# Folded adaLN + FFN kernel: the first four blocks of G made side by side in four PSUM banks

## The edit

V's first part and the W blocks 0 to 3 (`wq`, a new input laid out by step of o) are loaded in six pairs of transfers, of 1, 1, 1, 1, 2 and 2 steps. For each piece TensorE adds that piece's matmuls to blocks 0 to 3, which stand in PSUM banks 4 to 7. Blocks 4 to 8 go on as before. `wq` lies where `vt2` will be, so `vt2` is loaded after block 3, and split beside blocks 4 to 7. A's transposed copy is split, and the mask's set-up runs, after block 3 instead of blocks 6 and 7. The warm-up has 19 transposes instead of 24.

```diff
+NQ = 4
+STEPS = [(0, 1), (1, 2), (2, 3), (3, 4), (4, 6), (6, 8)]
-WARM_UP = 24
+WARM_UP = 19
...
+        def w_count(q):
+            return q - NQ + 1
+        def bank_of(m):
+            return NQ + m if m < NQ else BANK_G[(m + 1) % 2]
...
-            def load_v1(p):
-                sp.dma_start(flat(vt1_raw[:, JP * p:JP * p + JP, :]), v1[p]).then_inc(v1_landed[p], 16)
+            def load_first(p):
+                j0, j1 = STEPS[p]
+                at = slice(j0 * HALF, j1 * HALF)
+                sp.dma_start(flat(vt1_raw[:, j0:j1, :]), v1[:, at]).then_inc(v1_landed[p], 16)
+                sp.dma_start(flat(wq_raw[:, j0:j1, :]), wq[:, at]).then_inc(wq_landed[p], 16)
...
+            for p in range(len(STEPS)):
+                load_first(p)
             load_w(4)
-            load_v2(1)
             load_w(5)
...
+            load_w(6)
+            load_w(7)
+            sp.wait_ge(g_ready, NQ)
+            for p in range(PIECES):
+                load_v2(p)
             load_w(8)
             load_w(9)
...
-            def split_v1(p):
+            def split_first(p):
+                j = slice(*STEPS[p])
                 act.wait_ge(v1_landed[p], 16)
-                j = slice(JP * p, JP * p + JP)
                 copy(vt1_hi[:, j, :], vt1_raw[:, j, :]).then_inc(v1_hi, 1)
+                act.wait_ge(wq_landed[p], 16)
+                copy(wq_hi[:, j, :], wq_raw[:, j, :]).then_inc(wq_hi_done, 1)
...
-                if 2 <= m < 2 + PIECES:
-                    split_v2(m - 2)
-                if m == 6:
+                if NQ <= m < NQ + PIECES:
+                    split_v2(m - NQ)
+                if m == 3:
...
-                if m == 7:
+                if m == 3:
                     set_up()
...
+            def first(m, left, j, right, start=False, stop=False):
+                return nc.tensor.matmul(ps[:, bank_of(m), :], left[:, j, m * P:(m + 1) * P], right[:, j, :],
+                                        start=start, stop=stop, skip_group_check=True)
+
+            pe.wait_ge(v1_hi, 1)
+            pe.wait_ge(wq_hi_done, 1)
+            for m in range(NQ):
+                first(m, wq_hi, 0, vt1_hi, start=True)
+            pe.wait_ge(v1_split, 1)
+            for m in range(NQ):
+                first(m, wq_hi, 0, vt1_lo)
+            pe.wait_ge(wq_split, 1)
+            for m in range(NQ):
+                first(m, wq_lo, 0, vt1_hi)
+            for p in range(1, len(STEPS)):
+                pe.wait_ge(v1_split, p + 1)
+                pe.wait_ge(wq_split, p + 1)
+                for m in range(NQ):
+                    for j in range(*STEPS[p]):
+                        first(m, wq_hi, j, vt1_hi)
+                        first(m, wq_hi, j, vt1_lo)
+                        last = first(m, wq_lo, j, vt1_hi, stop=j == KO - 1)
+                    if p == len(STEPS) - 1:
+                        last.then_inc(g_ready, 1)
+
+            for m in range(NQ, KG):
...
```

More of the change, by code:

```diff
@@ L50, with adaln_ffn_kernel @@
 BANK_X, BANK_Y, BANK_V, BANK_W = range(4)
-def adaln_ffn_kernel(nc, x, xt, ids, w9, awt, v1, v2, bias, assign, out):
+def adaln_ffn_kernel(nc, x, xt, ids, w9, wq, awt, v1, v2, bias, assign, out):
     x_t = x.rearrange("b s d -> (b s) d")
@@ L124, in adaln_ffn_kernel @@
         gb3_hi = sb("gb3_hi", [P, 3, HALF], F32R)
+        with ExitStack() as first_blocks:
+            wq_raw, wq_lo = sb_split("wq", [P, KO, NQ * P], first_blocks)
+            pad0 = sb("pad0", [P, KO * (4 * A2 - NQ * P)], F32, first_blocks)
+            wq_hi = sb("wq_hi", [P, KO, NQ * P], F32R, first_blocks)
         with ExitStack() as sweeps:
@@ L171, in adaln_ffn_kernel @@
         ps_hgt = ps[:, BANK_HGT, 0:2 * P]
[L173 to L176, removed]
+        wq_landed = [sem(f"wq_landed{p}") for p in range(len(STEPS))]
+        wq_hi_done = sem("wq_hi_done")
+        wq_split = sem("wq_split")
+        v1_landed = [sem(f"v1_landed{p}") for p in range(len(STEPS))]
         v2_landed = [sem(f"v2_landed{p}") for p in range(PIECES)]
@@ L276, in load_w @@
                 if q <= KG:
-                    if q >= 2:
-                        sp.wait_ge(w_split, q - 1)
+                    if q >= NQ + 2:
+                        sp.wait_ge(w_split, w_count(q - 2))
                     sp.dma_start(flat(wraw[b][:]), w9[W9[q]]).then_inc(w_landed[b], 16)
@@ L302, in store @@
                 sp.dma_start(out_t[(2 * i + c) * P:(2 * i + c + 1) * P, :], nat[s][c][:]).then_inc(out_stored[s][c], 16)
[L304 to L314, removed]
+            for p in range(len(STEPS)):
+                load_first(p)
             load_w(4)
-            load_v2(1)
             load_w(5)
-            load_v2(2)
-            load_w(6)
-            load_v2(3)
             sp.dma_start(flat(awt_raw[:]), awt).then_inc(awt_landed, 16)
-            load_w(7)
             sp.dma_start(ids_raw[:], ids.partition_broadcast(P)).then_inc(ids_landed, 16)
             sp.dma_start(as_raw[:], assign.partition_broadcast(C)).then_inc(assign_landed, 16)
+            load_w(6)
[3 more added lines that the diff above has]
+                load_v2(p)
             load_w(8)
@@ L396, in split_w @@
                 b = q % 2
-                if q >= 2:
+                if q >= NQ + 2:
                     act.wait_ge(g_ready, blocks_before(q - 2))
-                act.wait_ge(w_landed[b], 16 * (q // 2 + 1))
+                act.wait_ge(w_landed[b], 16 * ((q - NQ) // 2 + 1))
                 copy(w_hi[b][:], (wraw if q <= KG else w_in_place)[b][:]).then_inc(w_hi_done, 1)
-            def split_v1(p):
+            def split_first(p):
+                j = slice(*STEPS[p])
                 act.wait_ge(v1_landed[p], 16)
-                j = slice(JP * p, JP * p + JP)
                 copy(vt1_hi[:, j, :], vt1_raw[:, j, :]).then_inc(v1_hi, 1)
+                act.wait_ge(wq_landed[p], 16)
+                copy(wq_hi[:, j, :], wq_raw[:, j, :]).then_inc(wq_hi_done, 1)
             def split_v2(p):
@@ L419, in t_part @@
                 copy(gop_hi_t[:, :, jj, :], gop_raw[:, T1:T4 + 1, jj, :]).then_inc(t_hi, 1)
[L421 to L430, removed]
+            for p in range(len(STEPS)):
+                split_first(p)
+            split_w(4)
+            split_w(5)
             def split_x(c, n):
@@ L433, in split_x @@
                 if n == 0:
-                    act.wait_ge(w_split, KG + c)
+                    act.wait_ge(w_split, w_count(KD + c))
                 else:
@@ L442, in _ @@
                     split_x(1, 0)
-                else:
+                elif m >= NQ:
                     split_w(m + 2)
                 act.wait_ge(g_ready, m + 1)
-                src = ps[:, BANK_G[(m + 1) % 2], :]
+                src = ps[:, bank_of(m), :]
                 halves = src[:, 0:2 * A1].rearrange("p (h f) -> p h f", h=2)
@@ L586, in split_w, with split_first @@
                 b = q % 2
-                dve.wait_ge(w_hi_done, q + 1)
+                dve.wait_ge(w_hi_done, w_count(q))
                 rest(w_lo[b][:], (wraw if q <= KG else w_in_place)[b][:], w_hi[b][:]).then_inc(w_split, 1)
-            def split_v1(p):
+            def split_first(p):
+                j = slice(*STEPS[p])
                 dve.wait_ge(v1_hi, p + 1)
-                j = slice(JP * p, JP * p + JP)
                 rest(vt1_lo[:, j, :], vt1_raw[:, j, :], vt1_hi[:, j, :]).then_inc(v1_split, 1)
+                dve.wait_ge(wq_hi_done, p + 1)
+                rest(wq_lo[:, j, :], wq_raw[:, j, :], wq_hi[:, j, :]).then_inc(wq_split, 1)
             def split_v2(p):
@@ L656, in _ @@
                     split_x(1, 0)
-                else:
+                elif m >= NQ:
                     split_w(m + 2)
                 dve.wait_ge(g_evicted, m + 1)
-                cent = ps[:, BANK_G[(m + 1) % 2], 2 * A1:HALF]
+                cent = ps[:, bank_of(m), 2 * A1:HALF]
                 if m == 0:
@@ L931, in _ @@
                 nc.tensor.transpose(ps[:, 0, 0:P], ident[:], ident[:])
-            for m in range(KG):
+            def first(m, left, j, right, start=False, stop=False):
[22 more added lines that the diff above has]
+            for m in range(NQ, KG):
                 b = m % 2
-                dst = ps[:, BANK_G[(m + 1) % 2], :]
-                if m >= 2:
+                if m >= NQ + 2:
                     pe.wait_ge(cent_split, m - 1)
-                if m >= 1:
-                    pe.wait_ge(w_split, m + 1)
+                pe.wait_ge(w_split, w_count(m))
                 for j in range(KO):
[L941 to L948, removed]
+                    last = three(ps[:, bank_of(m), :], w_hi[b][:, j, :], w_lo[b][:, j, :], vt1_hi[:, j, :], vt1_lo[:, j, :],
                                  j == 0, j == KO - 1)
@@ L955, in chunk @@
                 if c == 0:
-                    pe.wait_ge(w_split, q + 1)
+                    pe.wait_ge(w_split, w_count(q))
                 if n == 0:
@@ L1104, in _ @@
                     column_mask()
```

(8 more changed lines are left out.)

## The program it belongs to

```python
base   = einsum('btd,od->bto', x, W)                  # x: 8 x 256 x 1024, W: 1024 x 1024
gates  = top2_softmax(x @ Wr.T + 5 * one_hot(ids))    # 8 experts
y      = base + 2 * einsum('bter,bte,eor->bto', einsum('btd,erd->bter', x, A), gates, B)
dots   = softmax(y @ centroids.T / 0.1)               # 64 clusters
hits   = dots > 0.01
row_sel, query_sel = hits.any(0)[assignments], hits.any(1)
out    = x + where(query_sel & row_sel, y @ V.T + bias, 0)   # V: the ffn weight, 1024 x 1024
```

## Baseline

| what | before |
|---|---|
| time, median of 3 runs (lowest to highest) | 349.85 us (349.26 to 349.99) |
| profiled execution: its time, its span | 350.19 us, 348.1 us |
| TensorE matmul busy | 337.4 us, 97% |
| VectorE busy | 254.1 us, 73% |
| ScalarE busy | 134.0 us, 39% |
| chain that ended last | TensorE 94%, DMA 2%, VectorE 2%, issue 1% |
| idle of TensorE before line 925's matmuls of G | 3.1 us, ended by `vt_lo` of line 580 |

### Its profile

How to read it: one execution, slowest core, us unless ns; L and a number is a source line. 1 busy time by engine, 2 the same in 40 slices (tenths; PEclk the granted TensorE clock), 3 DMA queues, 4 the chain that set the end, 5 groups by cost and what they waited for, 6 DMA issues and landing times.

```text
span 348.1 us, 4828 instructions
## 1 busy us (share of the span) xinstructions
PE 337.4 (97%) x1892; PEld 296.7 (85%) x1892; DVE 254.1 (73%) x439; ACT 134.0 (39%) x215; POOL 1.0 (0%) x9
## 2 busy tenths in 40 slices
PE   6799999999999999999999999999999999999993
PEld 6588888999999999999887888888888888888882
DVE  2627669557787787788976979849498494984926
ACT  4616464334564555645452422333223332233120
POOL 1000000000000000000000000000000000000000
PEclk9999999999999999999999999999999999999997
DMA  7576440345334333333813162733707336060303
GB/s 270 188 274 265 154 183 16 105 124 180 118 100 148 122 121 122 124 119 122 316 47 122 60 225 79 247 115 123 240 1 247 117 124 237 2 241 0 122 0 121
DMA packets 13782, 49.10 MB, mean 141 GB/s; under 512 B 1664, under 2 KB 1664, under 8 KB 13760
## 3 DMA queue, kind: packets, MB, share of 16 engines
q1 hardware_dynamic: 13760, 48.80, 40.1%
HBM read 40.41 MB, written 8.39 MB: 140 GB/s over the span
## 4 chain that ended last, share of the span: by engine, by line
PE 94%; DMA 2%; DVE 2%; issue 1%; ACT 0%; SPq 0%; DVEq 0%
PE ps L925 31%; PE ps L926 31%; PE ps L927 31%; DMA vt_raw<-in_v 2%; PE ps L985 1%; DVE u L838 0%; DVE vt_lo L580 0%; ACT vt_hi L393 0%; DVE u L902 0%; DVE u L814 0%; DVE nat L908 0%; DVE u L583 0%; ACT u L393 0%; PE ps L1047 0%; SPq L307 0%
## 5 line engine op out<-in xcount | busy, mean ns | idle before, releaser
L925 PE MATMUL ps<-vt_hi,w_hi 128*128 128x288 f32 (+1 forms) x216 | 71.4, 330 | 3.1 <-DVE vt_lo L580 3.1
L926 PE MATMUL ps<-vt_lo,w_hi 128*128 128x288 f32 (+1 forms) x216 | 70.4, 326 | 0.0
L927 PE MATMUL ps<-vt_hi,w_lo 128*128 128x288 f32 (+1 forms) x216 | 70.4, 326 | 0.0
L393 ACT ACTIVATE u<-ps 128x512 f32<-128x512 f32 x32 | 19.1, 598 | 88.5 <-PE ps L927 59.0
L926 PE MATMUL ps<-gop_lo,sl_s_hi 128*128 128x512 f32 x128 | 49.8, 389 | 0.0
L925 PEld LDWEIGHTS ps<-vt_hi,w_hi 128*128 128x128 f32 x216 | 40.6, 188 | 6.6 <-DVE vt_lo L580 2.4
L926 PEld LDWEIGHTS ps<-vt_lo,w_hi 128*128 128x128 f32 x216 | 40.6, 188 | 2.8
L927 PEld LDWEIGHTS ps<-vt_hi,w_lo 128*128 128x128 f32 x216 | 40.5, 188 | 2.8
L925 PE MATMUL ps<-gop_hi_t,sl_s_hi 128*128 128x512 f32 x96 | 37.5, 390 | 0.0
L927 PE MATMUL ps<-gop_hi_t,sl_s_lo 128*128 128x512 f32 x96 | 37.4, 389 | 0.0
L925 PE MATMUL ps<-aw_hi,xt_hi 128*128 128x200 f32 x128 | 35.5, 278 | 0.1
(11 more groups left out here) (123 smaller groups left out, 637.3 us busy)
## 6 DMA issues: line engine op xcount, KB each, us to landing
xt_raw<-in_xt SPq DMA_DIRECT2D x32, 512.0 KB, 4.0
nat<-in_x SPq DMA_DIRECT2D x16, 512.0 KB, 4.3
out<-nat SPq DMA_DIRECT2D x15, 512.0 KB, 2.7
wraw<-in_w SPq DMA_DIRECT2D x9, 512.0 KB, 3.4
w_raw<-in_w SPq DMA_DIRECT2D x8, 512.0 KB, 3.3
vt_raw<-in_v SPq DMA_DIRECT2D x4, 576.0 KB, 4.5
vt_raw<-in_v SPq DMA_DIRECT2D x4, 512.0 KB, 7.3
awt_raw<-in_awt SPq DMA_DIRECT2D x1, 544.0 KB, 6.0
```

Source lines behind the costliest of these rows:

```text
L393: return nc.scalar.activation(dst, src, ACT.Copy)
L925: nc.tensor.matmul(dst, l_hi, r_hi, start=start, stop=False, skip_group_check=True)
L926: nc.tensor.matmul(dst, l_hi, r_lo, start=False, stop=False, skip_group_check=True)
L927: return nc.tensor.matmul(dst, l_lo, r_hi, start=False, stop=stop, skip_group_check=True)
```

## On the chip

The kernel now needs 1.2% less time.

| | before | after |
|---|---|---|
| time, median (lowest to highest) | 349.77 us (349.26 to 349.99, 4 runs) | 345.54 us (345.02 to 345.90, 4 runs) |
| ratio to before, 95% interval | 1 | 0.9882 [0.9865, 0.9899] |
| profiled execution: its time, its span | 350.19 us, 348.1 us | 345.21 us, 343.2 us |
| last matmul of block 8 starts | 58.91 us | 54.47 us |
| first token product starts | 62.57 us | 57.85 us |

The account below looks back on a forecast made before the run. TensorE was taken to bound the kernel, busy for 337.4 of 348.1 us. Its dense start moves from 10.2 to about 6.3 us, 3.9 us less, with nothing counted for VectorE: 345.9 us, range 345.0 to 347.2.

Parts of the forecast that it names:

- The start of the dense stretch: Point from which TensorE runs without a hole: forecast to move from 10.2 to about 6.3 us, 3.9 us less.
- the hole in front of the second step: TensorE before the second step: fourth transfer may land late, split at about 9.05 instead of 8.3 us, a 0.7 us hole.
- The first product: Start of TensorE's products: set by the warm-up, 5.6 us, and the second transfer near 5 us, its rounded copy near 5.6.
- VectorE: Block 6 wants VectorE after the moved set-up, V's second part is split a block before use; nothing counted for both.
- a slack of 1 to 2 us at block 6: Estimated room at block 6, which wants VectorE after the moved set-up: 1 to 2 us, so nothing was counted.
- The rival that did not come: Loads at the start: 256 KB transfers land one by one, 2.42 us apart, giving about 355.8 us; chance of slower 0.03.

## Looking back

### Why the prediction was right

**The main cause.** The time fell from 349.77 to 345.54 us because each step of V that lands now feeds twelve matmuls (2.72 us) instead of three (0.68 us), and the first steps land in pieces small enough to start early. So TensorE no longer runs out of V: before, it waited 1.12 us ahead of its first product and 2.01 us ahead of the third step, and its products stood as if they had run densely from 10.2 us on; now that point is 5.7 us. By the last matmul of G that is 58.91 - 54.47 = 4.44 us. Neither half does it alone. With V's small transfers alone the kernel before took 350.32 us, no gain: its next block of W stands behind all of V, and TensorE waited 1.10 us for it. With four blocks side by side but pieces of two steps it took 348.49 us, a ratio of 0.9959 and about a third of the gain. With two blocks side by side instead of four it took 348.06 us, with a wait of 1.68 us for the first piece of two steps.

**The start of the dense stretch.** It was put at 6.3 us, 3.9 us less than before; it came to 5.74, 4.44 less. The step that was mis-sized is the hole in front of the second step, 0.7 us, from a fourth transfer as late as the third was before, at 7.73 us. It landed at 6.84, and the second step began at 8.34 instead of the 9.05 forecast, a hole of about 0.1. The caution wasn't empty: in the run with the mask's set-up and A's split back in their old places the same transfer landed at 7.50 and TensorE waited 0.59 us there.

**The first product.** It was forecast at 5.6 us, from a warm-up of 19 transposes and a second transfer near 5 us; it came at 5.43, with the second transfer landed by 4.66. What the forecast didn't see is why the warm-up is there: the rate of the products behind it. With none, the first twelve products took 5.26 us instead of 2.7, and the kernel 347.51 us. With 24 instead of 19 it took 345.75, so the five that were taken out are no sizeable part of the gain.

**VectorE.** For the moved set-up and the later split of V's second part nothing was counted, with a slack of 1 to 2 us at block 6. The slack was there and larger: the rest of block 6's W was ready at 35.7 us, and the block's turn comes about 38.4 (5.74 + 6 x 5.44). But the move was worth something. It took away a wait of 0.28 us that the first token product had before (62.57 - 58.91 = 3.66 us behind G, now 3.38), and it was necessary: with the set-up and A's split back in their old places VectorE reached the centroids' rest at 60.69 instead of 55.70, TensorE stood still for 2.36 us, the granted clock fell to 0.50 for about 3 us, and the kernel took 349.98 us. Nothing of the later load of V's second part shows: all four pieces were split before the products that use them.

**The sum.** Start 4.44 and token product 0.28 make 4.72 of the 4.9 us by which the profiled spans differ (348.1 and 343.2); the other 0.2 us lie behind the first token product and were not followed. The medians differ by 4.2, since the profiled execution of before (350.19) was above its median and that of the changed kernel (345.21) below. The forecast took 3.9 us, read from that slow execution, off the median 349.85: that it missed the medians' difference by only 0.3 us, and the traced sum by 0.8, is in part luck.

**The rival that did not come.** Transfers that land 2.42 us apart, one by one, would have made it 355.8 us. They ran side by side: V's and W's first four had landed by 6.84 us, and from 10 to 16 us the transfers moved 418 GB/s.

### What to carry to other kernels

When TensorE waits for an operand that is loaded once and used by many blocks, let every piece that lands feed several output blocks in separate PSUM banks, until a step's matmuls outlast the load and the splits of the largest piece; here four blocks did and two did not. Cut the first pieces small, for they set the first product (pieces of two steps cost 2.0 us of start and 1.4 us of clock), and keep TensorE busy up to it. Work that is moved for memory's sake shifts the load of the engine that splits: look for its room in the same change.

### What the runs showed of the hardware that was not expected

- A short pause can cost twice. Behind pauses of 1.96 us (pieces of two steps), 2.33 us (kernel before with the set-up moved) and 2.36 us (set-up put back) the granted clock showed 0.50, the lower of the two levels of 1.2 and 2.4 GHz, for 3 to 4 us of products; the last of these cost 1.7 us on top of the wait, and there the fall came only after the products had resumed (clock 1.00 from 61 to 62 us, 0.84 from 62 to 63, 0.50 from 63 to 66). The traced execution of the kernel before had a pause of 2.0 us ahead of its third step without it, and products 0.23 us apart behind it. That this is why the kernel before scatters from 348.7 to 352.1 us, and the changed one, which has no such pause, from 345.0 to 346.2, fits the mean clocks (0.985 to 0.992 in the executions of the kernel before above 351.5 us, at least 0.994 in all of the changed kernel's), but it is only argued: those executions have no trace here. The kernel with the set-up put back shows the same in one: 347.7 us twice at mean clocks of 0.995 and 0.996, 349.6 to 351.7 eight times at 0.987 to 0.992.
- At the very start the clock column did not show the rate. Without a warm-up it said 1.00 while products followed at 0.44 us. The Trainium skill, TensorE: Matmul & The Clock Gate, section What's actually happening, says that the array's default state is the throttled one and that activity releases it; the runs with and without warm-up agree. Its section Seeing it yourself warns that the recorded clock events have been seen to be unreliable; the 1.00 beside 0.44 us agrees with that too. Read the distance of equal matmuls there, not the column.
- The moment at which TensorE came to its full rate moved from execution to execution: by the distance of equal instructions, within 24 transposes in one, in the middle of the first four products in another of the same start. With 42 bf16 matmuls from 0.99 us on instead of 19 transposes from 1.51 it came within the matmuls in one trace (42 in 4.23 us) and only among the products in another (42 in 4.66 us, then 1.54 us for four products instead of 0.91).
- The first transfers land slowly: from 4.03 to 8.91 us, the landings of V's first and third pieces, four more transfers of 256 KB came in, 1.05 MB or about 0.2 MB/us, while later ones reach 0.41. By the stretches the transfers moved 266 GB/s from 4 to 8 us at a DMA share of 0.95, and 418 from 10 to 16 at 1.03. Why was not tried and stays open.
- Moving two of the first four transfers to ScalarE's queue delayed the others: V's first piece landed 0.8 us later (4.96 instead of 4.15). The Trainium skill, DMA: Bandwidth & Descriptors, section Issuing engines are not separate DMA queues, says that transfers issued from different engines run on the same 16 DMA engines and interleave; this run agrees.
